# Another assignment of PSUM pairs to the stages of the first and last laps of a pipelined top-k attention

### Which function is being tuned?

```python
xn = _layernorm(x)
q, k, v = heads(xn @ Wq + bq), heads(xn @ Wk + bk), heads(xn @ Wv + bv)
qn = q / jnp.maximum(jnp.linalg.norm(q, axis=-1, keepdims=True), 1e-12)
kn = k / jnp.maximum(jnp.linalg.norm(k, axis=-1, keepdims=True), 1e-12)
scores = jnp.einsum('bhqd,bhkd->bhqk', qn, kn)
temp = jax.nn.sigmoid(xn.mean(axis=1) @ Wt + bt) + 0.5
scores = scores / temp[:, None, None, :]
vals, idx = jax.lax.top_k(scores, S // 4)
w = jax.nn.softmax(vals, axis=-1)
attn = zeros.at[rows, idx].set(w)
out = jnp.einsum('bhqk,bhkd->bhqd', attn, v) @ Wo + bo
gate = jax.nn.sigmoid(xn @ Wg + bg)
attn_out = gate * out + (1.0 - gate) * xn
x = x + attn_out + xn @ jnp.sign(weight).T
```

### What was edited?

A function `slot_of(job, i, g)` takes the place of the table `SLOT` wherever a job's pair is looked up for the stages `c0` to `c3` and `f`, and in the counts of jobs per pair. In the unrolled laps it gives: `c0` in laps 0 and 1 pairs 0 and 1 in turn, in lap 2 pair 1 (before: 0); `c3` from lap 32 on pair 0 (before: 1); `c2` in lap 33 pair 2 (before: 0); `f` in lap 35 pairs 0 and 1 in turn (before: 1). The loop and all else keep their pairs.

```diff
+def slot_of(job, i, g):
+
+    if static(i):
+        if job == "c0" and i < 2:
+            return g % 2
+        if job == "c0" and i == 2:
+            return 1
+        if job == "c3" and i >= B:
+            return 0
+        if job == "c2" and i == B + 1:
+            return 2
+        if job == "f" and i == B + 3:
+            return g % 2
+    return SLOT[job]
...
         def njobs(k):
-            return lambda i: sum(1 for g in range(STEPS) for j in jobs(i, g) if SLOT[j] == k)
+            return lambda i: sum(1 for g in range(STEPS) for j in jobs(i, g) if slot_of(j, i, g) == k)
...
         def wait_full(eng, i, g, job):
-            wait(eng, full[SLOT[job]], i, slot_index(i, g, job) + 1)
+            wait(eng, full[slot_of(job, i, g)], i, slot_index(i, g, job) + 1)
...
-                        if SLOT[j] == SLOT[job]:
+                        if slot_of(j, ii, gg) == slot_of(job, i, g):
                             before.append((gg, j))
...
-                            mm = pe.matmul(slot[SLOT[st]][:, hh * 512 + kt * S:hh * 512 + (kt + 1) * S],
+                            mm = pe.matmul(slot[slot_of(st, i, g)][:, hh * 512 + kt * S:hh * 512 + (kt + 1) * S],
                                            operand(k_stack, st, h, kt * P, P), operand(q_stack, st, h, 0, S), start=True, stop=True)
-                    mm.then_inc(full[SLOT[st]].sem, 1)
+                    mm.then_inc(full[slot_of(st, i, g)].sem, 1)
```

More of the change, by code:

```diff
@@ L371, in slot_index @@
         def slot_index(i, g, job):
-            k, n = SLOT[job], 0
+            k, n = slot_of(job, i, g), 0
             for gg in range(g + 1):
@@ L377, in slot_index @@
                         return n
-                    n += SLOT[j] == k
+                    n += slot_of(j, i, gg) == k
         def wait_full(eng, i, g, job):
-            wait(eng, full[SLOT[job]], i, slot_index(i, g, job) + 1)
+            wait(eng, full[slot_of(job, i, g)], i, slot_index(i, g, job) + 1)
         def readers(name, i, g):
@@ L856, in sign @@
                     wait_full(act, i, g, C[j])
-                    act.activation(mask_a[j][:, :, :, :].rearrange("p a t s -> p (a t s)"), slot[SLOT[C[j]]][:, :],
+                    act.activation(mask_a[j][:, :, :, :].rearrange("p a t s -> p (a t s)"), slot[slot_of(C[j], i, g)][:, :],
                                    ACT.Sign).then_inc(s_mask[j].sem, 1)
@@ L937, in body @@
                         wait_full(act, i, g, "f")
-                        act.activation(weights[g % 2][:, :, :, :].rearrange("p a t s -> p (a t s)"), slot[SLOT["f"]][:, :], ACT.Exp,
+                        act.activation(weights[g % 2][:, :, :, :].rearrange("p a t s -> p (a t s)"), slot[slot_of("f", i, g)][:, :], ACT.Exp,
                                        scale=scale_now[:, 0:1]).then_inc(s_exp.sem, 1)
@@ L1200, in body @@
                         wait_full(dve, i, g, "c3")
-                        dve.tensor_scalar(mask_d[g % 2][:, :, :, :].rearrange("p a t s -> p (a t s)"), slot[SLOT["c3"]][:, :], 0.0, None,
+                        dve.tensor_scalar(mask_d[g % 2][:, :, :, :].rearrange("p a t s -> p (a t s)"), slot[slot_of("c3", i, g)][:, :], 0.0, None,
                                           ALU.is_ge).then_inc(s_dmask.sem, 1)
@@ L1227, in body @@
                         wait(dve, s_exp, i, g + 1)
-                        dve.scalar_tensor_tensor(out=weights[g % 2][:, :, :, :].rearrange("p a t s -> p (a t s)"), in0=slot[SLOT["f"]][:, :], scalar=0.0,
+                        dve.scalar_tensor_tensor(out=weights[g % 2][:, :, :, :].rearrange("p a t s -> p (a t s)"), in0=slot[slot_of("f", i, g)][:, :], scalar=0.0,
                                                  in1=weights[g % 2][:, :, :, :].rearrange("p a t s -> p (a t s)"),
```

### What did one profiled run look like?

One profiled execution on the slowest core, in us unless ns is written; L12 is line 12 of the kernel. 1 busy time (PEld: TensorE's weight loads), 2 busy tenths in 40 slices (PEclk: granted clock), 3 DMA queues, 4 the chain that ended last, 5 costly groups with the idle time before them and its releaser, 6 DMA issues. The chain is left out here.

```text
span 2004.9 us, 69822 instructions
## 1 busy us (share of the span) xinstructions
PE 1587.7 (79%) x21949; PEld 1247.7 (62%) x21950; DVE 1674.2 (84%) x3778; ACT 1525.3 (76%) x2198; POOL 1539.3 (77%) x4113
## 2 busy tenths in 40 slices
PE   2367889999999889999999988999999888766322
PEld 1245666777777777777777777777777776654211
DVE  5321799999999999999999999999999998897565
ACT  2355798888898888888889888888898998654310
POOL 5565788888988888888888888888899888785200
PEclk9855999999999999999999999999999999895555
DMA  1211111111111111111111111111111110000010
GB/s 34 80 57 50 56 51 50 52 48 48 53 54 54 54 54 54 54 49 41 53 53 50 49 49 51 50 50 51 46 53 53 53 54 13 9 8 7 13 58 26
DMA packets 87093, 92.18 MB, mean 46 GB/s; under 512 B 7072, under 2 KB 82400, under 8 KB 82400
## 3 DMA queue, kind: packets, MB, share of 16 engines
q1 hardware_dynamic: 85344, 90.02, 13.1%
q10 hardware_dynamic: 1664, 1.05, 0.2%
HBM read 45.95 MB, written 41.16 MB: 43 GB/s over the span
## 5 line engine op out<-in xcount | busy, mean ns | idle before, releaser
L629 PE MATMUL slot<-q_stack,k_stack 128*128 (+1 forms) x5120 | 816.8, 291 | 187.1 <-DVE mask_d L1201 124.1
L857 ACT ACTIVATE mask_a<-slot 128x1024 bf16<-128x1024 f32 x768 | 764.5, 1025 | 110.5 <-PE slot L629 98.9
L629 PEld LDWEIGHTS slot<-q_stack,k_stack 128*128 (+1 forms) x5120 | 486.3, 101 | 408.8 <-issue 169.0
L1152 DVE MAX8 top<-p_sel 128x8 f32<-128x256 f32 x1024 | 387.4, 419 | 40.5 <-issue 35.9
L1201 DVE TENSOR_SCALAR mask_d<-slot 128x1024 bf16<-128x1024 f32 x256 | 311.1, 1215 | 61.3 <-PE slot L629 58.5
L660 PE MATMUL p_sel<-k_stack,q_stack 128*128 (+1 forms) x1024 | 267.2, 284 | 28.8 <-DVE top L1152 25.9
L663 PE MATMUL p_sel<-neg_ident,mask_d 128*128 128x128 bf16 x2048 | 268.8, 227 | 0.0
L640 PE MATMUL p_cnt<-half_bf,mask_a 128*128 128x1 bf16 x6144 | 232.2, 164 | 14.6 <-ACT mask_a L857 13.9
L640 PEld LDWEIGHTS p_cnt<-half_bf,mask_a 128*128 128x128 bf16 x6144 | 216.7, 97 | 27.3 <-ACT mask_a L857 16.0
L663 PEld LDWEIGHTS p_sel<-neg_ident,mask_d 128*128 128x128 bf16 x2048 | 206.7, 101 | 17.1
L680 PE MATMUL slot<-v_parts,p_hi 128*128 (+1 forms) x2048 | 159.5, 178 | 33.4 <-DVE p_lo L1218 18.5
(11 more groups left out here) (254 smaller groups left out, 3279.7 us busy)
## 6 DMA issues: line engine op xcount, KB each, us to landing
k_stack<-parts_scratch SPq DMA_DIRECT2D x32, 576.0 KB
q_stack<-parts_scratch SPq DMA_DIRECT2D x96, 192.0 KB
parts_scratch<-parts SPq DMA_DIRECT2D x64, 192.0 KB, 2.2
value_scratch<-v_parts SPq DMA_DIRECT2D x32, 200.0 KB, 2.1
q_stack<-thrT SPq DMA_DIRECT2D x320, 12.0 KB
x_in<-in_L_attn_x SPq DMA_DIRECT2D x32, 128.0 KB, 2.2
base_scratch<-base_r SPq DMA_DIRECT2D x32, 128.0 KB, 1.8
gate_scratch<-gate_r SPq DMA_DIRECT2D x32, 128.0 KB, 1.7
```

What stands on the lines that cost most here:

```text
L629: mm = pe.matmul(slot[SLOT[st]][:, hh * 512 + kt * S:hh * 512 + (kt + 1) * S], operand(k_stack, st, h, kt * P, P), operand(q_stack, st, h, ...
L857: act.activation(mask_a[j][:, :, :, :].rearrange("p a t s -> p (a t s)"), slot[SLOT[C[j]]][:, :], ACT.Sign).then_inc(s_mask[j].sem, 1)
L1152: ins = dve.max(top8[gp // 4][:, qt, hp, :], p_sel[:, qt * S:(qt + 1) * S])
```

### What were the times without the change?

| | |
|---|---|
| profiled execution, own time | 2006.86 us |
| its span | 2004.9 us |
| TensorE matmul busy | 1587.7 us (79%) |
| VectorE busy | 1674.2 us (84%) |
| ScalarE busy | 1525.3 us (76%) |
| GpSimd busy | 1539.3 us (77%) |
| signs, L857 | 768 of 1025 ns |
| picking masks, L1201 | 256 of 1215 ns |
| granted TensorE clock, 40 slices | 9855999999999999999999999999999999895555 |

### Faster or slower?

The edit cost 4.6% of the run time.

After the change the kernel takes 2099.39 us (median; 2098.0 to 2103.65) against 2008.09 us before: ratio 1.0461, 95% interval 1.0442 to 1.0481. It is slower by 91 us where 13 us less were forecast.

What follows compares the result with a forecast made beforehand. The prediction took VectorE, almost without gaps, to bound the middle laps, unchanged. Gains of about 5 us (lap 2), 7 (lap 34) and 1 (laps 32 and 33) summed to 13 us less: 1995 us, range 1987 to 2004.

Steps and rivals of the forecast that it cites:

- The step that failed: Middle laps: nothing changes there, as VectorE has almost no gaps; the change acts only in laps 0 to 2 and 32 to 35.
- The named way to the other side: Laps 32 and 33: waits for the third sign, 1 us each in eight steps; 2018 us; chance of slower 0.04.
- Laps 0, 1 and 35 gain nothing: Laps 0, 1: mask count waits for the same sign; lap 35: casts precede ScalarE's next exponential; no gain.
- Lap 2, 5 us from running the first stage's scores during the third sign: Lap 2: first-stage scores on their own pair run during the third sign; 0.8 us in six steps, about 5 us.
- Lap 34, 7 us from making the exponential stage's scores under the picking mask: Lap 34: with picking on pair 0, exponential-stage scores run under the mask; 0.9 us in eight steps, 7 us.
- Laps 32 and 33, 1 us together: Laps 32 and 33: VectorE idles only 0.34 us before the mask and 0.22 before the search; about 1 us together.
- the sum of the first and last laps: Gains of lap 2, lap 34, and laps 32 and 33 added: 13 us less, 1995 us.

### Why was the prediction wrong?

**The main cause** of the 91 us is not in the laps whose PSUM pairs were dealt out anew. The new pairs gave TensorE one more wait instruction ahead of the loop (3,843 instead of 3,842 instructions), and with that the code of its loop (laps 5 to 28, 1,658 instructions) was fetched anew in each lap. A lap took 57.6 us instead of 52.8, and 23 laps lost 111 us, from which the stretches ahead of them and behind them took back 8 and 10. The old pairs with one idle wait instruction more ahead of the loop took 2123.45 us against 2005.37, with the same 258 code packets instead of 51 and the same laps of 57.5 us. The new pairs with one wait less took 1981.64 us, with 51 packets and laps of 52.9 us. With 128 instructions more and the old pairs it was 2004.97 us, and with 127 more and the new pairs 1978.88: it is the place of the loop in the code that counts, and the number of instructions does not. What makes a place slow stays open.

**The step that failed** is the first: that nothing changes in the middle laps, since no pair changes there and VectorE has almost no gaps. The pairs in the loop did stay, but its code lay elsewhere, and what the forecast put at nothing came to 4.8 us a lap. The trace of before had two facts that could have raised the question: the instruction queue moved 51 packets in the whole run and none from 500 to 1000 us, so the loop's code stayed with TensorE from lap to lap. That it could stop doing so by one instruction, no row of before showed.

The Trainium skill, page "Runtime: NRT & Kernel Launch", section "Instruction fetch mechanics", says that TensorE's instruction memory holds 128 KiB. It is refilled in blocks of 16 KiB, or 256 instructions, by the same section of the Trainium skill. The packets of 16.4 KB agree with this; by that page the loop would fill 1,658 / 256 = 6.5 of 8 blocks held, an estimate. The Trainium skill also says there that a taken branch whose target is not in the current window of two pages forces a fetch of the target page before execution can go on. The stall of 4.40 us at a lap's start, with two packets in it, agrees with this; the kernel before does not, as its loop is longer than two such pages and yet fetched nothing from 500 to 1000 us, and there the measurement decides. Which boundary the one instruction crossed, no run here shows.

**The named way to the other side** was that picking scores in lap 32, and value products in lap 33, would wait for the third sign on their new pair, at 1 us a step. It did not happen: with the loop back at its old speed lap 32 took 44.2 us instead of 51.2 and lap 33 took 43.3 instead of 45.2.

**Laps 0, 1 and 35 gain nothing:** right. With the new pairs and the loop back at its old speed lap 2 starts at 144.9 us instead of 144.6, and lap 35 takes 52.1 us instead of 52.5. TensorE's count of a mask waits for the same sign as the next scores.

**Lap 2, 5 us from running the first stage's scores during the third sign:** the mechanism was right and the size too small. The lap went from 50.2 to 40.8 us. The forecast took 0.8 us in six steps; but TensorE's granted clock in this lap also went from 0.50, its lower level of 1.2 GHz, to 0.81, which the forecast held fixed. In lap 1 it was low in both, 0.56 before the change and 0.54 with the new pairs. ScalarE's waits for scores ahead of its signs fell from 15.1 us (16 waits) to 9.2 us (8 waits); how the 9.4 us divide between the wait and the clock is open.

**Lap 34, 7 us from making the exponential stage's scores under the picking mask:** the mechanism was right, and 7.9 us came of it (49.7 to 41.8). TensorE's waits for the mask ahead of scores, 9.4 us in 7 waits, are gone (4.6 us of waits for the mask stand ahead of its counts instead), and VectorE's idle time ahead of its searches fell from 6.7 to 0.2 us. That the size came out so near is in part luck: the granted clock, which the forecast held fixed, rose here too, from 0.59 to 0.76, and its part is not shown apart.

**Laps 32 and 33, 1 us together:** 8.9 us. The forecast read the gaps of 0.34 and 0.22 us from one late step of lap 32 and took them for the lap. Over all of lap 32 VectorE idled 9.7 us ahead of masks and searches, and 2.8 us with the new pairs: 6.9 of the 7.0 us that this lap gained. TensorE's waits for the mask on the shared pair, 10.3 us in 8 waits, are gone as in lap 34 (5.4 us stand ahead of its counts instead). The earlier steps of lap 32 had the longer gaps: VectorE idled up to 1.10 us before a mask and 1.28 us before a search, as in these rows of the timeline of VectorE before the change, and the granted clock was 0.83 against 1.00 with the new pairs.

```profile
1708.21 1.23 DVE L1201 TENSOR_SCALAR mask_d<-slot 128x1024 bf16<-128x1024 f32 x1 [1.09 <-PE slot L629]
...
1723.88 0.43 DVE L1152 MAX8 top<-p_sel 128x8 f32<-128x256 f32 x1 [1.28 <-issue]
```

So the sum of the first and last laps was mis-sized too: 24 us (2005.37 to 1981.64, with the new pairs and one wait less) where 13 were forecast.

### What carries over to other kernels?

When a change touches unrolled code around a loop, compare the instruction queue's packets in the middle of the loop before and after, and the length of a loop's lap, before looking at the changed stages. If packets appear there that were not there before, move the loop by some idle instructions ahead of it and measure again: here 127 idle wait instructions took the changed kernel from 2099 us to 1979 us. A wait that program order already covers can cost far more than its own time, as it is an instruction (here 118 us); and a gap read from one step of a lap is not the gap of the lap.

### What did the runs show of the hardware?

One TensorE instruction ahead of a loop that is otherwise the same cost the kernel 118 us (2005.37 to 2123.45). In the slow place it fetched 9 packets of 16.4 KB in each lap, in the fast place none, and there was nothing in between: 51 or 258 packets in all six kernels. The loop holds about 6.6 packets (1,658 instructions; about 12,850 in TensorE's program over 51 packets is 252 a packet), yet a slow lap fetched 9, more than the loop itself fills. A loop of 6.6 packets lies in 7 or in 8 of them, by where it begins; that the slow place is one with 8 is an estimate from these numbers, and no run shows where in a packet the loop began. Three places were tried, 0, 1 and 128 instructions on, of which one is slow; how many of the others are is open.
